# Degree sums with the bin one-hots as weights, and sixteen more columns placed by TensorE

### Which function is being tuned?

```python
deg = segment_sum(ones(edges), dst, num_segments=6250)   # with one self loop a node
dinv = rsqrt(deg)
msg = h[src] * (dinv[src] * dinv[dst])[:, None]
out = segment_sum(msg, dst) + b
```

### What was edited?

The operands of the degree products change places: the 49 bin one-hots become the weights and the 128 lane one-hots the moving columns, so the sums come out as 49 rows of 128 and are turned once, after the close, by a transpose into another bank. TensorE places 26 batches instead of 25, and GpSimd scatters 384 columns instead of 400. The loops that spread the degree batches over the placing batches stop at 50 batches.

```diff
@@ -37,7 +37,7 @@
 BIN = 64
 LN_EPS = 1e-5
 CB = 16
-XPE = 25 * CB
+XPE = 26 * CB
 CW = 8
 RW = NBIN * CW
 HALF = float(2 ** 16)
@@ -340,8 +340,10 @@
         slots_of = lambda g: 3 if g is g1 else 1
         spot = lambda j, c, w: PS[2 * j + c][:, 0:w] if c < 2 else PS[4][:, j * w:(j + 1) * w]
         assert len(g2.chunks) == 3 and g2.chunks[2][1] <= 256
-        DEG = PS[1][:, 448:448 + NBIN]
-        assert len(g1.chunks) == 2 and g1.chunks[1][1] <= 448
+        DEG = PS[1][0:NBIN, 512 - P:512]
+        assert len(g1.chunks) == 2 and g1.chunks[1][1] <= 512 - P
+        deg_rows = tiles[0:NBIN, U * D:U * D + P]
+        s_degt = sem("degrees_turned")
         full_turns = g2.NT // P // 4 + 1
         BIASED = g1.NT // G // 4 - 1
         s_xb, s_pad = sem("x_biased"), sem("padded")
@@ -614,7 +616,7 @@
                 for to, _, w, _ in products(g):
                     last = mm(to, zero16[:, 0:P], zero16[:, 0:w], start=start, stop=stop, skip_group_check=True)
                 if g.with_degree:
-                    last = mm(DEG, zero16[:, 0:P], zero16[:, 0:NBIN], start=start, stop=stop, skip_group_check=True)
+                    last = mm(DEG, zero16[:, 0:NBIN], zero16[:, 0:P], start=start, stop=stop, skip_group_check=True)
                 return last
 
             def count_round(g, r):
@@ -688,12 +690,15 @@
             def degrees(b):
                 pe.wait_ge(s_dg, b + 1)
                 for k in range(CB):
-                    last = mm(DEG, deg_lo[0:g1.EP, :, k], deg_bin[0:g1.EP, :, k], start=False, stop=False,
+                    last = mm(DEG, deg_bin[0:g1.EP, :, k], deg_lo[0:g1.EP, :, k], start=False, stop=False,
                               skip_group_check=True)
                 last.then_inc(s_dgd, 1)
 
             def sort_close(g):
                 edge(g, False, True).then_inc(g.s_done, 1)
+                if g.with_degree:
+                    pe.wait_ge(s_deg, 1)
+                    nc.tensor.transpose(PS[7][:, 0:NBIN], deg_rows, ident[0:NBIN, 0:NBIN]).then_inc(s_degt, 1)
 
                 pe.wait_ge(g.s_cmp, 1)
                 for c, (at, w) in enumerate(g.chunks):
@@ -771,7 +776,7 @@
                             times_w(u - 1)
                         if u < NBIN:
                             turn_x(u)
-                    if q % 2 == 1:
+                    if q % 2 == 1 and 2 * b + q // 2 < g1.T // CB:
                         degrees(2 * b + q // 2)
                     for k in range(4):
                         place_first(b * CB + 4 * q + k)
@@ -970,8 +975,8 @@
                         if u < NBIN:
                             keep_turned(u)
 
-            act.wait_ge(s_deg, 1)
-            nc.scalar.activation(one[1][:, 0:NBIN], one[0][:, 0:NBIN], ACT.Sqrt).then_inc(s_degq, 1)
+            act.wait_ge(s_degt, 1)
+            nc.scalar.activation(one[1][:, 0:NBIN], PS[7][:, 0:NBIN], ACT.Sqrt).then_inc(s_degq, 1)
 
             def keep_relu(u):
                 s = ph[1]
@@ -1470,7 +1475,7 @@
                         bases(g2)
                     if 8 <= b < 24:
                         rank_hots(g2, rounds2 + 4 * (b - 8) + q)
-                    if q % 2 == 0:
+                    if q % 2 == 0 and 2 * b + q // 2 < g1.T // CB:
                         degrees(2 * b + q // 2)
                     for k in range(4):
                         high(b * CB + 4 * q + k)
@@ -1491,7 +1496,7 @@
             ranked(g2, 0, g2.T)
             ch.step(v.tensor_scalar(g2.rank[:, :], g2.rank[:, :], -1.0, None, ALU.mult))
             vec.wait_ge(g1.s_done, 1)
-            v.tensor_scalar(one[0][:, nb], DEG, 1.0, None, ALU.add).then_inc(s_deg, 1)
+            v.tensor_scalar(deg_rows, DEG, 1.0, None, ALU.add).then_inc(s_deg, 1)
             vec.wait_ge(s_degq, 1)
             ch.step(v.reciprocal(dinv[:, nb], one[1][:, nb]))
             vec.sem_inc(s_dinv, 1)
```

### What did one profiled run look like?

How to read it: one execution, slowest core, us unless ns; L and a number is a source line. 1 busy time by engine, 2 the same in 40 slices (tenths; PEclk the granted TensorE clock), 3 DMA queues, 4 the chain that set the end, 5 groups by cost and what they waited for, 6 DMA issues and landing times.

```text
span 5087.6 us, 90667 instructions
## 1 busy us (share of the span) xinstructions
PE 4174.6 (82%) x23982; PEld 2664.4 (52%) x23982; DVE 3472.6 (68%) x9272; ACT 1929.0 (38%) x5275; POOL 3373.0 (66%) x3304
## 2 busy tenths in 40 slices
PE   6789968888888888888888866988989888877750
PEld 3567854444444454444444444555655555556640
DVE  7788876666666666666666667666666665576666
ACT  0778974444444434444444412111212111122220
POOL 3888867777777737777777743777777776644420
PEclk9999989999999999999999966999999999975555
DMA  1200024333333353333333354222222258852228
GB/s 30 52 2 2 2 57 140 102 102 101 102 101 101 102 89 105 102 101 102 101 101 102 101 107 91 46 49 53 49 53 49 46 51 43 47 75 92 92 70 275
DMA packets 252049, 405.67 MB, mean 80 GB/s; under 512 B 76000, under 2 KB 166558, under 8 KB 251800
## 3 DMA queue, kind: packets, MB, share of 16 engines
q0 software_dynamic: 126976, 229.92, 24.6%
q1 hardware_dynamic: 88476, 140.24, 8.6%
q10 hardware_dynamic: 36348, 32.38, 1.9%
HBM read 342.66 MB, written 59.21 MB: 79 GB/s over the span
## 4 chain that ended last, share of the span: by engine, by line
POOL 58%; issue 22%; PE 10%; DVE 5%; DMA 4%; DVEq 0%; SPq 0%; ACT 0%; POOLq 0%
POOL phase L543 29%; POOL big L579 19%; POOL gcn_scattered L534 10%; PE ps L886 3%; PE ps L894 3%; PE ps L675 1%; DMA phase<-expert_out 1%; DMA big<-gat_table,gat_tables 1%; PE ps L742 1%; DMA phase<-gcn_table,gcn_tables 1%; PE ps L718 1%; DVE phase L1741 1%; DVE big L1318 1%; PE ps L626 0%; DVE phase L1359 0%
## 5 line engine op out<-in xcount | busy, mean ns | idle before, releaser
L543 POOL DMA_INDIRECT phase<-gcn_table,gcn_tables x1664 | 1640.5, 986 | 608.9 <-issue 502.3
L579 POOL DMA_INDIRECT big<-gat_table,gat_tables x1072 | 1011.9, 944 | 371.3 <-issue 360.3
L675 PE MATMUL ps<-node_tiles 128*128 128x512 f16 (+1 forms) x6144 | 1105.5, 315 | 140.9 <-DVE node_tiles L1257 129.1
L742 PE MATMUL ps<-phase 128*128 128x256 f32 x3328 | 1067.2, 419 | 148.6 <-DMA phase<-gcn_table,gcn_tables 140.6
L1386 DVE TENSOR_TENSOR big<-big,ps 128x256 f32 x1664 | 695.9, 418 | 421.9 <-PE ps L742 337.1
L675 PEld LDWEIGHTS ps<-node_tiles 128*128 128x128 f16 x6144 | 510.8, 97 | 704.9 <-ACT node_tiles L926 158.7
L1578 DVE TENSOR_REDUCE red<-ps 128x4 f32<-128x512 f32 x1072 | 724.2, 684 | 221.3 <-PE ps L824 219.5
L919 ACT ACTIVATE node_tiles<-iota,late 128x128 f16<-128x128 f16 x1024 | 410.1, 401 | 1153.6 <-PE ps L675 1124.1
L742 PEld LDWEIGHTS ps<-phase 128*128 128x128 f32 x3328 | 530.3, 192 | 434.3 <-issue 165.9
L1257 DVE TENSOR_SCALAR node_tiles<-iota,late 128x1072 f16<-128x1072 f16 x1024 | 531.5, 519 | 294.4 <-PE ps L675 183.4
L926 ACT ACTIVATE node_tiles<-node_tiles,late 128x128 f16<-128x128 f16 x2048 | 670.0, 386 | 0.0
(11 more groups left out here) (278 smaller groups left out, 4079.4 us busy)
## 6 DMA issues: line engine op xcount, KB each, us to landing
phase<-gcn_table,gcn_tables POOLq DMA_INDIRECT x1664, 2.8
expert_out<-phase ACTq DMA_DIRECT2D x196, 128.0 KB
phase<-expert_out SPq DMA_DIRECT2D x49, 512.0 KB, 5.0
phase<-ffn_in_t SPq DMA_DIRECT2D x48, 512.0 KB
phase<-gat_dlo_rows SPq DMA_DIRECT2D x34, 512.0 KB, 3.6
big<-gat_table,gat_tables POOLq DMA_INDIRECT x1072
big<-gat_dlo_rows SPq DMA_DIRECT2D x33, 512.0 KB, 3.3
gcn_table<-big SPq DMA_DIRECT2D x14, 896.0 KB, 5.0
```

The costliest lines, as they stand in the source:

```text
L543: pool.indirect_dma_start(out=msg[t % RING], out_offset=None, in_=table[:, :], in_offset=bass.IndirectOffsetOnAxis(ap=g.idx[:, t:t + 1], a ...
L579: pool.indirect_dma_start(out=gat_rows[:, t, :], out_offset=None, in_=TR[:, :], in_offset=bass.IndirectOffsetOnAxis(ap=g2.idx[:, t:t + 1], ...
L675: last = mm(to, g.oh_lo[0:g.EP, k, j, :], g.oh_hi[0:g.EP, k, at:at + w], start=False, stop=False, skip_group_check=True)
L742: last = mm(PS[6 + k // 2 % 2][:, half:half + D], SC[:, h % 2, k, :], msg[slot], start=True, stop=True, skip_group_check=True)
```

### How long did it take before?

| | |
|---|---|
| profiled execution: own time, span | 5089.49 us, 5087.6 us |
| median of three runs | 5091.23 us |
| granted TensorE clock, mean of the span | 0.911 |
| TensorE busy in the span | 4174.6 us, 82% |
| GpSimd busy in the span | 3373.0 us, 66% |
| 560 to 640 us of the span: TensorE, VectorE, ScalarE, GpSimd busy | 80.00, 69.41, 74.19, 65.07 us |
| last scatter issued; first gather of the first convolution | 734.67 us; 761.39 us |

### What was expected?

The prediction took TensorE's close to set the time, with GpSimd's gathers following. Added batch +19, degree products -24, turn +0.7 and about 1 us less waiting for scatters gave 5 us faster, 5086 us, range 5070 to 5111.

### Did it help?

The edit cost 3.5% of the run time.

The changed kernel takes 5272.19 us, the median of eight runs (5260.94 to 5278.3), beside 5093.36 us for the kernel before in the same comparison: a ratio of 1.035, 95% interval 1.0339 to 1.0362. It is 179 us slower.

A forecast was written before the change was run, and what follows sets the result against it.

The forecast's parts named there:

- the price of the exchanged degree product: Degree products on TensorE: a pitch of 57 ns with 128 moving columns, so a degree batch falls by 0.6 us.
- The gain: Degree batches on TensorE: all fifty fall by 31 us, of which 24 us counted as passed on.
- The strongest way to the other side: Moving lanes, stride 16 elements, stream no faster than the strided weights did; nothing saved, the added batch remains: 5110 us.
- The added batch: One more placing batch on TensorE, bounded by ScalarE: 32 scalings at 0.59 us each, 19 us.
- the time moves with TensorE's close: Ahead of the first gather: sixteen scatters fewer take at least 24 us off GpSimd, but only TensorE's close moves the time.
- The turn of the sums: After the close of the degree sums: the turn costs about 0.7 us.

### Why was the prediction wrong?

The forecast was 5 us faster, 5086 us; the kernel became 179 us slower, far above the range.

**The step that failed** is the price of the exchanged degree product, with the bin one-hots as weights and the 128 lane one-hots moving. The prediction took a pitch of 57 ns (from the start of one product to the next), from four products elsewhere in the kernel whose moving columns are contiguous, and counted a gain of 31 us over fifty batches of sixteen, 24 us of it passed on. The lanes here lie 16 two-byte elements apart, and the product took 236 ns, where the kernel before has 96. With the exchange kept and only the lanes read contiguously (which sums other elements), it took 97 ns, and the kernel took 5124 us instead of 5272, 0.5% over the kernel before beside it instead of 3.5%. With the operands put back and the added placing batch kept, it took 5115 us. That is the main cause of the outcome: strided columns that stream at 1.84 ns each, 128 of them where there had been 49.

The kernel before held the warning, read the wrong way round. Its 97 ns a product (1.55 us over 16) were put down to a strided load of 128 weights, with the 49 moving columns counted as cheap. With the moving columns contiguous and the weights still strided, the product took 59 ns; with the weights contiguous and the columns still strided, 91 ns. So the columns had set the pitch all along, at 1.85 ns each, and to move 128 of them in place of 49 would by that cost 2.6 times as much.

**The gain was too large as well.** With both operands contiguous the product did take 57 ns, and the kernel took 5092.77 us beside 5088.01, one run each. A batch then held TensorE for 1.01 us and not for sixteen times 57 ns (0.91), and it started 0.1 us later than with the lanes as weights, so the exchange was worth about half of the 24 us: the close came at 723.60 us, where with the added batch alone it came at 735.66. So even at the price it was given, the change had nothing to win.

**The strongest way to the other side** named the right operand and gave it too small a price: strided lanes that stream no faster than the old weights would save nothing, 5110 us. It capped the loss at the old 97 ns, because it took the same wrong row for its bound.

The Trainium skill, "SBUF — State Buffer", under "Door 1: The DMA port swizzle", says that consecutive accesses to one 16-byte line run at full bandwidth and that "each access that crosses to a new line pays a penalty". This case's runs agree for TensorE's moving operand: columns 32 bytes apart took 97 ns against 59 when contiguous for 49 of them, and 236 against 97 for 128, each pair under the same weights. No run tried a stride between 2 and 32 bytes.

**The clock was not in the sum.** At or just behind the end of 33 of 47 long degree batches the granted clock fell from its higher level to its lower one (2.4 to 1.2 GHz). Over 4.42 us behind one of them the mean was 0.61, where the kernel before had 1.00, and four columns took 4.42 us instead of 2.83; behind one without a fall they took 2.89. Over the placing the mean was 0.91 after 0.99, some 56 us of work by these rows. The batches themselves were equally long with and without a fall, so their 117 us (fifty at 3.89 instead of 1.55 us) are not the clock's. With the lanes contiguous the mean was 0.99 again, and so it was with 49 strided moving columns in either order. What in the long batches brings the falls was not varied alone, and the shares in the 176 us by which the close came later are an estimate.

**The added batch** was put at 19 us, bound by ScalarE. With the old operand order and 26 batches the close came 13.5 us later and the kernel took 5115 us beside 5100. The kind was right: the last columns waited for ScalarE and came 1.13 us apart, 18 us for sixteen. The placing had come to the last degree batch 4.7 us sooner than in the kernel before, and why is open. By itself this half of the change loses too, 0.3% with an interval of 0.18 to 0.41%.

**What held:** the time moves with TensorE's close far more than with GpSimd. The close moved by 176.0 us, the first gather by 173.9 and the span by 172.4. GpSimd's last scatter came 32 us earlier and little of that was used. The forecast gave it about 1 us; with the added batch alone, 3.4 us came back between the close and the first gather, 3.1 of them because SyncE's seven stores took 12.60 us instead of 15.70. In the kernel before the scatters still ran beside these stores; that this made the stores longer fits the rows and was not tested alone. The turn of the sums, put at 0.7 us, cost less: from VectorE's addition to its reciprocal 0.88 us (899.39 to 900.27) instead of 0.52 (722.46 to 722.98).

### What carries over to other kernels?

Before the operands of a product change places, write down the stride of each in memory: a strided moving operand was paid here by the column, 1.85 ns each, so the longer of the two is better kept as the weights, or the tile laid out anew. A pitch that two operands could explain is no price for either until one of them has been varied alone. And a stage whose engines are nearly full gives no room to a helper that ends earlier: sixteen scatters fewer gave back 3.4 us where the added batch cost 13.5.

### What did the runs show of the hardware?

- A moving column of two-byte elements that lies 32 bytes from the last cost 1.85 ns (91 ns for 49, 236 ns for 128); 128 contiguous ones ran at a pitch of 57 ns.
- A strided load of 49 weights was dearer than one of 128: 191 ns long and a pitch of 97 ns under 128 contiguous columns, against 166 ns and 59 ns for 128 strided weights over 49 contiguous columns. With 49 contiguous weights the load took 104 ns and the pitch was 57. The Trainium skill, "TensorE: Matmul & The Clock Gate", section "Weight-path perf modes — Fast Weight Load (FWL) and DoubleRow", has a faster load that is on when the weights are 128 and not FP32; the 59 against 97 ns agree with it, though no trace here shows whether that load was on.
- The clock could fall behind a stretch in which TensorE was busy throughout: 1.00 over 3.89 us of strided products, a mean of 0.61 over the 4.42 us behind them. It did so at 33 of 47 such batches. With a pitch of 97 ns or less no batch had a fall; the one fall of those kernels between 200 us and the close began while TensorE waited some 7 us for VectorE.
